# Value products of the attention placed after every pair of key tiles instead of after every second pair

**Profile.** The page is one execution under the profiler, slowest core; times in us unless marked ns, Lnnn a source line. Parts: engine busy times, 40 slices in busy tenths (PEclk is TensorE's granted clock), DMA queues, the critical chain, the costliest instruction groups (busy, mean ns, idle before and its releaser), DMA issues. The chain is left out here.

```text
span 950.0 us, 24410 instructions
## 1 busy us (share of the span) xinstructions
PE 866.1 (91%) x10317; PEld 607.8 (64%) x10317; DVE 679.1 (71%) x1022; ACT 528.2 (56%) x811; POOL 385.0 (41%) x294
## 2 busy tenths in 40 slices
PE   5998999999999999999999999987786499999995
PEld 2464776776766867757767757763444387776663
DVE  7765788656688555679666556676778759999893
ACT  3643454565354564454555545551567359988883
POOL 1130765345566345656444545555230032111112
PEclk9999999999999999999999999999987789999999
DMA  9354121352221232212333202206502839999993
GB/s 336 110 160 118 36 68 40 118 145 70 58 57 47 80 123 79 69 38 50 93 108 98 66 21 52 72 22 264 204 1 99 307 106 341 400 403 399 403 371 41
DMA packets 48453, 134.66 MB, mean 142 GB/s; under 512 B 9893, under 2 KB 11813, under 8 KB 44493
## 3 DMA queue, kind: packets, MB, share of 16 engines
q1 hardware_dynamic: 45354, 126.81, 39.6%
q0 software_dynamic: 2800, 6.04, 3.1%
q10 hardware_dynamic: 192, 0.26, 0.1%
HBM read 95.03 MB, written 11.31 MB: 112 GB/s over the span
## 5 line engine op out<-in xcount | busy, mean ns | idle before, releaser
L469 POOL TENSOR_TENSOR acc_pool<-acc_pool,pT 128x1024 f32<-128x1024 f32 x90 | 212.0, 2356 | 144.8 <-ACT pT L741 143.2
L741 ACT ACTIVATE pT<-ps_s 128x1024 f32<-128x1024 f32 x124 | 126.6, 1021 | 192.8 <-PE ps_s L925 192.7
L575 DVE TENSOR_REDUCE mpart<-ps_b 128x1 f32<-128x512 f32 x256 | 173.7, 685 | 74.2 <-PE ps_b L905 73.4
L889 PE MATMUL ps_a<-wv_hi,cT_hi 128*128 128x128 f16 x1024 | 183.5, 219 | 0.4 <-ACT kbias L658 0.4
L891 PE MATMUL ps_a<-wv_hi,cT_lo 128*128 128x128 f16 x1024 | 182.7, 219 | 0.0
L890 PE MATMUL ps_a<-wv_lo,cT_hi 128*128 128x128 f16 x1024 | 182.5, 219 | 0.0
L570 DVE TENSOR_TENSOR k_lo<-k_f,k_hi 128x512 f16<-128x512 f32 x64 | 77.1, 1204 | 65.9 <-ACT k_hi L714 65.9
L889 PEld LDWEIGHTS ps_a<-wv_hi,cT_hi 128*128 128x128 f16 x1024 | 99.8, 97 | 8.3 <-issue 5.9
L890 PEld LDWEIGHTS ps_a<-wv_lo,cT_hi 128*128 128x128 f16 x1024 | 100.2, 98 | 7.2
L925 PEld LDWEIGHTS ps_s<-q_stack,k_stack 101*128 101x128 f16 x992 | 72.0, 97 | 47.8 <-ACT pT L741 16.0
L925 PE MATMUL ps_s<-q_stack,k_stack 101*128 101x128 f16 x992 | 93.0, 219 | 9.8 <-ACT pT L741 8.9
(11 more groups left out here) (277 smaller groups left out, 1843.1 us busy)
## 6 DMA issues: line engine op xcount, KB each, us to landing
w_raw<-in_w SPq DMA_DIRECT2D x30, 2048.0 KB, 16.1
raw<-in_context SPq DMA_DIRECT2D x16, 1024.0 KB, 5.6
k_stack<-k_hi SPq DMA_DIRECT2D x252, 64.0 KB, 2.0
k_stack<-k_lo SPq DMA_DIRECT2D x128, 64.0 KB, 2.0
slots_in<-a_zeros SPq DMA_DIRECT2D x1, 3855.0 KB, 13.1
rows_in<-slots_in SPq DMA_DIRECT2D x15, 257.0 KB, 15.9
q_stack<-k_stack SPq DMA_DIRECT2D x12, 128.0 KB, 2.4
x_sb<-in_x SPq DMA_DIRECT2D x2, 512.0 KB, 4.3
```

What stands on the lines that cost most here:

```text
L469: nc.gpsimd.tensor_tensor(acc_pool[:, :], pT[:, 0, :] if p == 1 else acc_pool[:, :], pT[:, p % PT, :], ALU.add).then_inc(pool_add, 1)
L575: nc.vector.tensor_reduce(mpart[:, j, kb:kb + 1], bank_at(step)[:, :], AX.X, ALU.max).then_inc(p1_max, 1)
L741: nc.scalar.activation(pT[:, p % PT, :], scores(w, p)[:, :], ACT.Exp, scale=SM_SCALE).then_inc(exp_done, 1)
L889: nc.tensor.matmul(to, cT_hi[:, c, keys], t.wv_hi[:, c, col], start=(c == 0), stop=False)
```

**Old kernel.**

- Median time: 951.88 us
- Profiled execution: time, span: 951.88 us, 950.0 us
- TensorE matmul busy: 866.1 us (91%)
- VectorE / ScalarE / GpSimd busy: 679.1 / 528.2 / 385.0 us
- Value products (L939): 2048 passes, the first at 97.7 us, the last at 642.3 us
- Transposes of maxima (L912): 32 passes, 88.2 to 628.2 us

**Reference program.**

```python
xn = _layer_norm(x, g1, b1)
cn = _layer_norm(context, g2, b2)
q = (xn @ Wq.T).reshape(B, Tx, HEADS, HEAD_DIM)      # B 4, Tx 128, HEADS 16, HEAD_DIM 32
k = (cn @ Wk.T).reshape(B, Tc, HEADS, HEAD_DIM)      # Tc 2048
v = (cn @ Wv.T).reshape(B, Tc, HEADS, HEAD_DIM)
scores = jnp.einsum('bqhs,bkhs->bhqk', q, k) / np.sqrt(HEAD_DIM)
scores = jnp.where(context_mask[:, None, None, :], scores, -jnp.inf)
attn = jax.nn.softmax(scores, axis=-1)
out = jnp.einsum('bhqk,bkhs->bqhs', attn, v).reshape(B, T, C)
return out @ Wo.T + bo
```

**Change tried.** Each pair's two `av` steps now stand at the end of that pair, in every pair. In the last pair of a window `mt` becomes the first entry of the side steps, so that it comes right after the first heavy step, and the `av` steps come after the fourth. In windows with transposes in the last pair, these then come behind `mt`. The order changes for every engine that has a part in these steps; no operation is added or taken away.

```diff
     for p in range(NPAIR):
-        side = []
+        side = [("mt", w + 1)] if p == NPAIR - 1 and more else []
...
-        av = [("av", w, q, i) for q in (p - 1, p) for i in range(2)] if p % 2 else []
         for n in range(4):
-            if n == 3 and p == NPAIR - 1 and more:
-                steps.append(("mt", w + 1))
-                steps, av = steps + av, []
             steps += heavy[n:n + 1] + side[n:n + 1]
...
-        steps += late[0] + av + late[1]
+        steps += late[0] + [("av", w, p, 0), ("av", w, p, 1)] + late[1]
         if p == NPAIR - 1 and more:
             steps += [("s", w + 1, 0, 0), ("s", w + 1, 0, 1)]
```

**Predicted.** TensorE was taken to bound the sixteen attention windows, busy 90% or more of nearly every slice. The terms summed as 951.9 + 15 - 9 + 7 - 2 = 963 us, with a range of 954 to 971 us.

**Outcome.** Change in run time: +1.1%.

The changed kernel takes 962.3 us (median of 6 runs, 957.5 to 963.5), the kernel before beside it 951.6 us: a ratio of 1.0108, 95% interval 1.0081 to 1.0136. The profiled execution took 962.6 us.

What follows compares the result with a forecast made beforehand.

Steps and rivals of the forecast that it cites:

- The price of a block: In the attention windows on TensorE, a border pair costs some 0.24 us, with 64 more of them: +15 us.
- The gain at the window ends: At window ends, a 0.7 us block behind the last key matmuls covers most of TensorE's 15 stalls: -9 us.
- The earlier transpose of the maxima: At most of fifteen window borders, the transpose comes earlier and waits about 0.5 us longer for the maxima: +7 us.
- Waits on VectorE that absorb part of it: Away from the window borders, pauses of TensorE on VectorE absorb about 2 us.

**Why the prediction was right, and which of its terms were not.**

The forecast was 963 us, and the kernel takes 962.3 us, against 951.6 us before. The main cause is the one it named: the value products go from one block of 32 passes per two pairs to one of 16 per pair. That makes 62 more blocks that stand apart on TensorE, and each costs it about 0.23 us beyond its passes, 14.3 us in all. Part of that is won back at the window ends (the last of a window's eight pairs, where the order changes most) and from waits on VectorE, and the cross-attention, which is all that the change touches, ends 7.9 us later (651.2 us against 643.3 us).

That the total came out within 1 us is partly luck. The forecast terms add up to +11 us, all of it in attention, where the traces have +7.9 us; the rest of the kernel was 2.8 us longer in the profile after, though nothing was changed there.

- **The price of a block, forecast at 0.24 us, +15 us in all: right.** Blocks of 8, 16 and 32 passes hold TensorE for 0.45, 0.67 and 1.11 us, which is 0.22 us for eight passes and 0.23 us for the block. The forecast counted 64 more blocks; 62 stand apart, at 14.3 us. With only the products split and the window ends left as they were, the kernel took 964.5 us against 954.3 us beside it, and with each block of the changed kernel cut once more 988.8 us. The Trainium skill, in "TensorEngine Tiling (Array Packing)", section Key Properties, says that a change of the tiling mode drains the engine. The trace agrees as far as it goes: the blocks in column tiles of 32 pay a border between 128-wide matmuls, while four FP32 transposes that are 128 wide take only 0.45 us from the start of the first to the next FP16 matmul, 0.11 us each, so the FP32 format alone is not what costs. A block behind such a transpose pays the same 0.09 us ahead of it (0.20 us from start to start, less 0.11 us) as one behind an FP16 matmul (0.31 us less 0.22 us). At both borders of a block the weight load does not run ahead of its matmul, as it does elsewhere. No run changed the width of the tiles alone.
- **The gain at the window ends, forecast at -9 us: right.** Before, ScalarE evicted a key block in two steps (0.69 and 0.63 us) ahead of a window's first exponential, and TensorE stood 0.7 to 0.8 us at 14 window ends (the fifteenth wait that the forecast counted lies inside the last window and stayed). In the changed kernel 0.1 us of it is left, 9.2 us won. With the products put behind the key matmuls alone, blocks long and the transpose of the maxima left in place, the kernel took 945.5 us, 8.8 us less than before.
- **The earlier transpose of the maxima, forecast to wait 7 us longer: the wrong step.** In the changed kernel it waits only 0.7 us more in all (2.0 us against 1.3 us). What the forecast left out is that the transpose, a tile of 4 columns, now stands alone between 128-wide matmuls: it takes 0.41 us there, against 0.17 us ahead of the products (a block with it 1.28 us, without 1.11 us). Fourteen of them make 3.3 us, so the step cost 4 us, and for the most part not the way that was forecast. With long blocks the forecast mechanism does act: moving the transpose forward then cost 8.6 us of attention, 8.2 of them waits on VectorE. Short blocks give VectorE more time, by the half block at the end of the pair before and by what TensorE loses at every block; how much each of the two gives was not separated.
- **Waits on VectorE that absorb part of it, forecast at 2 us: too low.** They fell by 3.6 us, from 5.0 to 1.4 us.

Added up for attention: 14.3 for 62 blocks, 3.3 for the lone transposes, 0.7 for the maxima, less 9.2 and less 3.6, and 0.5 by which the first transpose came later, is 6.0 us against 7.9 us in the trace. The distances between the starts of TensorE's matmuls show where the other 2 us are to be looked for: pauses under 0.15 us, which no row of waits lists, are some 1.8 us longer in all than before, beyond the 0.1 us left at each window end.

The other 2.8 us of the 10.7 us between the two spans lie behind attention, where nothing was changed. From the end of attention to the end of the kernel the five other profiles took 309.5 to 311.5 us and that of the kernel before 306.7 us. That is taken for the difference between executions. The kernel before spread over 8 us, and its median was 951.6 us beside the changed kernel and 954.3 us beside the experiments. This spread goes with the granted clock: of its 19 executions there the eight with a mean clock of 0.973 or more took 949.6 to 953.0 us, the eleven with 0.971 or less 953.7 to 957.6 us. In the profiles the clock falls behind attention, to 0.81 to 0.83 of full speed between 700 and 800 us. It does not tell why the profile of the kernel before was the shortest there: its mean clock behind attention was 0.92, that of the others 0.91 to 0.93.

Not run: the split with late products and the transpose of the maxima left in place. The split alone (+10.6 us of attention) and the late products alone (-7.3 us) are 3.3 us together, and the whole change is +7.9 us. Of the 4.6 us between them 2.0 us are TensorE's waits for the maxima, of which the split alone has none at its window ends, and 1.3 us are what is left of the stall at 14 window ends, where the late products with long blocks left nothing. The rest is open.

**What to carry to other kernels.**

On a TensorE that has no slack, count the blocks of narrow-tile matmuls between full-width ones, not only the passes: here each block cost 0.23 us, as much as eight of its passes, so such work belongs together. When TensorE stalls on an activation, look at what stands ahead of it in ScalarE's queue; matmuls that are ready anyway, put between the producer of that other work and the scores, closed a stall of 0.7 to 0.8 us at each window end, and a block shorter by 0.22 us left 0.22 us of it open. Take such moves one at a time: with long blocks the move of the products was worth 0.9%, and the move of a small transpose beside it took that back. Do not count on their effects to add up either.

**What the runs showed that was not expected.**

- Moving one transpose of two passes (that of the maxima) forward by two projection steps cost 8.6 us of attention over 15 windows when the blocks were long (waits at 11 ends, the longest 1.6 us), and only 0.7 us of waiting when half a block stood ahead of it.
- A small transpose of 4 columns costs 0.17 us when it shares a block with the column-tiled products and 0.41 us alone: narrow tiles of different widths (4 and 32 columns) shared one border here.
- The effects of the split and of the new window end did not add up: 10.6 and 1.3 us of attention one by one, 7.9 us together, as short blocks take away most of the waits on VectorE that the window end brings with long ones.
- More borders made TensorE wait less: in the changed kernel the waits on VectorE fell from 5.0 to 1.4 us. A page on which waits shrink and the busy time grows can belong to a slower kernel.
